# A new order of work in the attention part of a fused image, S4 and routed-transformer kernel

## The chip, the cores and the metric

The kernel runs on one core of one Trainium2 chip. The metric is the device time of one execution in microseconds (us); several executions give a median. One further execution is recorded by the hardware profiler, and all rows below come from it. Engines: PE (TensorE, with PEld for its weight loads), DVE (VectorE), ACT (ScalarE), POOL (GpSimd), and SP, which here only issues DMAs.

## The reference

```python
h = concat([patch_embed(x), txt], axis=1)             # 64 sequences, 144 tokens, 256 wide
h = h + silu(s4_convolution(layernorm(h)))            # along the sequences
y = layernorm(h)                                      # the routed block works on y
w = y @ router_w + router_b
sel = the 17 best tokens of each sequence, in order of place
q, k = rope(heads(rms(y[sel]) @ wq)), rope(heads(rms(y[sel]) @ wk))   # 16 heads of 16
a = softmax(q @ k.T / 4 + mask[sel, sel])             # mask rows picked by token number
x1 = y[sel] + (a @ v) @ wo
x2 = x1 + gelu(rms(x1) @ w1) @ w2
h = h + scatter(x2 * w[sel]) + y * (not above the 18th best weight)
```

All of it is computed in float32, on 64 sequences of 144 tokens. 17 x 64 = 1088 rows take part in the routed block.

## The kernel before, in words

The kernel is written for the five engines by hand: each engine has one list of instructions that it runs in order, and semaphores join them. No scheduler moves anything. The change touches only what comes after the top-17 search, at about 190 us.

From there the work is: the token numbers become one-hot rows in `su` (DVE, four pairs, semaphore `oh`). PE multiplies the tables of cosines and sines by them (`cs`, eight products, evicted by ACT in `rope_columns`). POOL gathers the picked rows of h by 16 indirect DMAs into `h1s`. DVE and ACT write the other result rows, `h0` times a factor plus an offset, nine groups `c` of 8 rows each: ACT those up to `OUT_ACT` = 5, DVE the other four (32 instructions). SP stores each group when it is done, and loads w1 and w2 behind the stores (`rows_out` waits until all have landed; several tiles of the later work lie in `h0`).

The routed rows are worked in four stages, `g` = 0 to 3, of 16 sequences (272 columns). For each stage there are: `routed_statistics`, `routed_deviations`, `routed_factors`, `routed` (the norms of the picked rows, DVE and ACT in turn, and in DVE's `routed` the token weights by L1180); `project` (PE turns the rows, `xt`, by a product with the diagonals that ACT makes in `first_diagonals`, ACT evicts them in `turn`; q and k products, two of each; DVE's rotary step of four instructions for each of the four); `spread_keys` (DVE one half, ACT the other); `values`; `scores` (64 products into four banks); `softmax` and `weights` on DVE around `exps` on ACT; `attend` (256 small products), between whose parts the first half of the w2 products of stage g-1 is issued (`outer`); `heads_out` on DVE; `merge` (the wo products, added on DVE); `second_rms`; `hidden(g-1)` (x2t and the w1 products of the stage before, with the gelu on ACT); `outer(g-1)` (w2) and `back(g-1)` (PE turns the result, DVE adds it, POOL scatters the rows).

The mask of each stage is found by products: `u` (eight products with the mask's rows, `masks` on PE) are evicted into `su[:, 2:4]`, and 128 small ones then pick the columns (`mask`).

The large products go through four PSUM banks in turn. `gemm_plan` lists them in PE's order; a product may start when the one four places ahead of it in the list has been evicted, and `BY_ACT` says which engine evicts it:

```python
plan += project(0) + [("u", s, i) for s in range(SG) for i in range(2)] + [("mask", 0, 0)]
```

The order on PE in a stage is scores(g), project(g+1), values(g+1), hidden(g-1), attend(g), outer(g-1), merge(g), back(g-1). On DVE it is softmax(g), project(g+1), weights(g), spread_keys(g+1), heads_out(g), outer, merge, back. On ACT the four pairs of rope evictions lie around the first statistics: `rope_columns(0)`, then deviation 0 and the scaling of the rows of stage 0, `rope_columns(1)`, the diagonals, `rope_columns(2)` and `(3)`.

Of the kernel before, what the change touches and what calls it, by code (L numbers as in the profile page):

```python
# [24 lines left out]
P = 128  # L25
S = 64
TOK = 144
# [36 lines left out]
OUT_ACT = 5  # L64
RW_ACT = 15
# [10 lines left out]
def gemm_plan():  # L76
# [28 lines left out]
BY_ACT = ("cs", "xt", "v", "x2t", "h")  # L105


def build(nc, a, out):
    with ExitStack() as ctx:
# [96 lines left out]
        def col(name, n=1):  # L206
# [42 lines left out]
            hrow h2row fin va outca outcv outd outd01 mbank h1out poolw""".split()  # L249
# [156 lines left out]
        def _(pe):  # L406
# [109 lines left out]
            def masks():  # L516
# [15 lines left out]
                pe.wait_ge(s["evv"], emptied[use_of[("u", SG - 1, 1)]][1])  # L532
# [119 lines left out]
            values(0)  # L652
            masks()
            for g in range(SG):
                scores(g)
                if g + 1 < SG:
                    project(g + 1)
                    if g >= 1:
                        values(g + 1)

                if g >= 1:
                    hidden(g - 1)
                attend(g)
                if g == 0:
                    values(g + 1)
# [12 lines left out]
        def _(act):  # L678
# [113 lines left out]
            def project(g):  # L792
                if g == 0:

                    act.wait_ge(s["eva"], emptied[use_of[("cs", SG - 1, 1)]][1])
                else:
                    first_diagonals(g)
# [58 lines left out]
            rope_columns(0)  # L856
# [8 lines left out]
            routed_deviations(2)  # L865
            routed_deviations(3)
            routed(1)
            values(0)
            spread_keys(0)
            routed(2)  # L870
            routed(3)
            for g in range(SG):
                if g >= 1:
                    second_diagonals(g - 1)
                if g + 1 < SG:
                    project(g + 1)
                    exps(g)
                    values(g + 1)
                    if g >= 1:
                        feed(g - 1)  # L880
                else:
                    feed(g - 1)
                    exps(g)
                if g + 1 < SG:
                    spread_keys(g + 1)
                if g >= 1:
                    hidden(g - 1)
                second_rms(g)
            second_diagonals(SG - 1)
# [5 lines left out]
        def _(v):  # L895
# [240 lines left out]
            link(v.memset(su[:, 3, :], 0.0))  # L1136
# [36 lines left out]
            def routed(g):  # L1173
# [3 lines left out]
                v.reciprocal(r1[:, q4], rms1[:, q4]).then_inc(s["rms1r"], 1)  # L1177
                for q in range(4 * g, 4 * g + 4):
# [3 lines left out]

            v.wait_ge(s["va"], 1)
            v.wait_ge(s["h1out"], 64)
            for c in range(OUT_ACT, NCH):
                for j in range(CH):
                    q = c * CH + j
                    ins = v.tensor_scalar(h0[:, q, :], h0[:, q, :], vec[:, V_A, q:q + 1], vec[:, V_B, q:q + 1],  # L1188
                                          ALU.mult, ALU.add)
                ins.then_inc(s["outcv"], 1)  # L1190
# [3 lines left out]

            link(v.memset(qT.rearrange("p h t i -> p (h t i)"), 0.0))
            routed_statistics(1)
            routed_factors(1)
            routed_statistics(2)
            routed_statistics(3)

            def mask_rows():
                for g in range(SG):
                    for i in range(2):
                        o = begin(("u", g, i))
                        rows = P if i == 0 else TOK - P
                        v.tensor_copy(su[0:rows, 2 + i, g * NC:(g + 1) * NC], o[0:rows, 0:NC]).then_inc(s["evv"], 1)

                v.wait_ge(s["evv"], emptied[use_of[("mask", 0, 0)] - 4][1])
                v.memset(bank(("mask", 0, 0))[:, 0:NC], 0.0).then_inc(s["mbank"], 1)

            def mask():
                o = begin(("mask", 0, 0))
                v.tensor_copy(msk, o[:, 0:NC].rearrange("p (q k) -> p q k", q=NQ)).then_inc(s["evv"], 1)
                v.wait_ge(s["evv"], emptied[use_of[("mask", 0, 0)]][1])

            def project(g):
# [5 lines left out]
                for h in range(2):  # L1222
                    for w in ("q", "k"):
                        o = begin((w, g, h))
                        if g == 0 and h == 0 and w == "q":

                            v.wait_ge(s["eva"], emptied[use_of[("cs", SG - 1, 1)]][1])
                        TT(tmp[:, 0], o[:, 0:NC], cs[:, 0, c0], ALU.mult)
# [20 lines left out]
            def softmax(g):  # L1249

                v.wait_ge(s["sc"], g + 1)
                if g >= 1:
                    v.wait_ge(s["pv"], g)
                p4 = pr.rearrange("p q c i -> p (q c) i")[:, :, 0:KSEL]
# [53 lines left out]
            def outer(g):  # L1308

                if g == 0:  # L1310

                    rows_out(v)
                    link(v.memset(yT.rearrange("p h t i -> p (h t i)"), 0.0))
                for h in range(2):
                    o = begin(("y", g, h))
                    if g >= 1:
                        v.wait_ge(s["gemm"], use_of[("yt", g - 1, 3)] + 1)
                    v.tensor_copy(yT[:, h, :, 0:KSEL], o[:, 0:NC].rearrange("p (t i) -> p t i", t=SQ)).then_inc(s["evv"], 1)
# [230 lines left out]
```

## Time and profile before

| | us |
|---|---|
| median of three runs (lowest, highest) | 430.56 (430.19, 437.21) |
| the profiled execution, and its span | 434.55, 432.3 |
| DVE's first softmax instruction of stages 0, 1, 2, 3 | 252.56, 287.13, 330.35, 372.38 |
| busy: PE, DVE, ACT, POOL | 290.1, 297.7, 196.5, 127.8 |

The times in the table's third line are places on the span's clock, which begins at the first instruction. "Idle before" in a row of the timeline says how long that engine had stood and what ended the wait; "issue" means a wait for nothing that the profile shows.

### The profile page before, as it was taken

To read this page: it belongs to the slowest core of one execution; us is meant where nothing else is said; L and a number is where in the kernel's file an instruction comes from. 1 tells how busy PE (TensorE), PEld (TensorE's weight loads), DVE (VectorE), ACT (ScalarE), POOL (GpSimd) and SP (SyncE) were. 2 spreads that over 40 slices of the span, in tenths; PEclk is the share of its full clock that TensorE was granted. 3 is DMA by queue.
4 is the path that set the end of the run, shared out by engine and by line. 5 is a ranking of instruction groups with operands and counts; after the bars stand their busy time and mean duration, and the time that the engine had idled before them with its cause. 6 is when DMAs were issued, how large, how long until landed. Compare 5 with 4: busy or idle time off the path is not lost.

```text
span 432.3 us, 9073 instructions
## 1 busy us (share of the span) xinstructions
PE 290.1 (67%) x3656; PEld 234.3 (54%) x3656; DVE 297.7 (69%) x774; ACT 196.5 (45%) x476; POOL 127.8 (30%) x134
## 2 busy tenths in 40 slices
PE   0058999349992000469489674588999799899890
PEld 0036778349991000349366364366687568668670
DVE  1892869837657999889897669768449935845312
ACT  1150405657875777594546230544705460540510
POOL 0850405520004998927519200000003000300303
PEclk9997999859997555586695997889999999989996
DMA  8999705803209892199950030000000000000000
GB/s 245 303 263 242 141 8 223 361 2 117 86 3 269 231 383 91 33 244 356 371 196 0 2 100 4 0 2 0 2 3 29 0 2 2 27 3 2 27 2 26
DMA packets 10834, 47.50 MB, mean 110 GB/s; under 512 B 3196, under 2 KB 6439, under 8 KB 7591
## 3 DMA queue, kind: packets, MB, share of 16 engines
q1 hardware_dynamic: 7737, 24.84, 19.6%
q10 hardware_dynamic: 944, 10.49, 7.9%
q0 software_dynamic: 2112, 11.61, 6.9%
q8 instruction: 29, 0.48, 0.5%
q14 instruction: 12, 0.10, 0.1%
HBM read 26.80 MB, written 21.10 MB: 111 GB/s over the span
## 4 chain that ended last, share of the span: by engine, by line
PE 44%; DVE 35%; ACT 7%; DMA 7%; issue 5%; SPq 1%; POOL 1%; DVEq 0%; ACTq 0%; POOLq 0%
PE psum L472 9%; PE psum L638 7%; DMA work<-in_b 7%; PE psum L627 6%; DVE st L1064 5%; PE psum L411 5%; PE psum L608 3%; DVE vec L907 3%; DVE st L1021 2%; DVE h L1188 2%; PE psum L593 2%; DVE work L1230 2%; PE psum L525 2%; DVE work L1232 2%; ACT h L816 1%
## 5 line engine op out<-in xcount | busy, mean ns | idle before, releaser
L1467 POOL DMA_INDIRECT out_rows<-work,small x16 | 15.9, 991 | 171.4 <-DVE work L1328 168.1
L472 PE MATMUL psum<-work 64*64 64x72 f32 x1024 | 39.7, 334 | 12.4 <-DVE work L1050 12.4
L472 PEld LDWEIGHTS psum<-work 64*64 64x64 f32 x1024 | 39.5, 213 | 12.7 <-issue 12.7
L1423 POOL TENSOR_TENSOR work<-h,rwb 128x1024 f32<-128x1024 f32 x15 | 34.7, 2342 | 31.2 <-DVE h L1055 31.2
L411 PE MATMUL psum<-work 128*128 128x256 f32 x96 | 27.0, 438 | 23.0 <-DMA work<-in_img 23.0
L627 PE MATMUL psum<-h 128*128 128x272 f32 x128 | 33.1, 414 | 6.3 <-ACT h L779 6.3
L411 PEld LDWEIGHTS psum<-work 128*128 128x128 f32 x96 | 20.3, 219 | 28.4 <-DMA work<-in_img 23.0
L779 ACT ACTIVATE work<-psum 128x256 f32<-128x256 f32 (+1 forms) x40 | 15.0, 383 | 42.4 <-PE psum L565 31.0
L1055 DVE TENSOR_TENSOR h<-h,work 128x1152 f32<-128x1152 f32 x16 | 21.6, 1357 | 18.0 <-ACT work L733 17.9
L638 PE MATMUL psum<-h,work 128*128 128x272 f32 x128 | 32.7, 402 | 0.0
L478 PE MATMUL psum<-vec,ident 128*64 128x72 f32 x4 | 0.7, 342 | 46.8 <-DVE vec L1079 46.8
L627 PEld LDWEIGHTS psum<-h 128*128 128x128 f32 x128 | 24.6, 197 | 13.9 <-ACT h L779 8.4
L749 ACT ACTIVATE work<-work 128x256 f32<-128x256 f32 x60 | 24.2, 404 | 11.7 <-POOL work L1423 11.7
L478 PEld LDWEIGHTS psum<-vec,ident 128*64 128x64 f32 x4 | 0.5, 219 | 47.0 <-DVE vec L1079 47.0
L638 PEld LDWEIGHTS psum<-h,work 128*128 128x128 f32 x128 | 23.3, 189 | 4.6
L1280 DVE TENSOR_SCALAR work<-psum,small 128x136 f32<-128x136 f32 x16 | 4.6, 354 | 30.2 <-PE psum L593 30.2
L726 ACT ACTIVATE work<-h,vec 128x256 f32<-128x256 f32 x35 | 17.6, 587 | 16.4 <-DVE vec L1010 16.4
L1021 DVE BATCH_NORM_STATS2 st<-h 128x6 f32<-128x256 f32 x72 | 24.2, 410 | 0.1
L565 PE MATMUL psum<-work 128*128 128x256 f32 x64 | 19.8, 450 | 5.9 <-DVE work L1230 5.9
L779 ACT ACTIVATE h<-psum 128x272 f32<-128x272 f32 (+1 forms) x48 | 17.7, 394 | 13.5 <-PE psum L627 10.4
L1412 POOL TENSOR_SCALAR work<-h,vec 128x256 f32<-128x256 f32 x29 | 16.5, 582 | 24.5 <-DVE vec L1010 24.5
L1064 DVE BATCH_NORM_STATS2 st<-h 128x6 f32<-128x256 f32 x72 | 23.6, 415 | 0.0
(250 smaller groups left out, 718.5 us busy)
## 6 DMA issues: line engine op xcount, KB each, us to landing
out_rows<-h SPq DMA_DIRECT2D x18, 512.0 KB, 6.8
h<-in_txt ACTq DMA_DIRECT2D x8, 512.0 KB, 21.2
h<-in_txt SPq DMA_DIRECT2D x8, 512.0 KB, 17.5
work<-in_img ACTq DMA_DIRECT2D x1, 1536.0 KB, 8.0
work<-in_img SPq DMA_DIRECT2D x1, 1536.0 KB, 20.9
h<-in_w SPq DMA_DIRECT2D x1, 1024.0 KB, 5.0
work<-in_w SPq DMA_DIRECT2D x1, 1024.0 KB, 5.3
work<-in_wT SPq DMA_DIRECT2D x1, 768.0 KB, 13.6
```

Of the source, the lines that this page charges most:

```text
L411: mm(embedded(j), img[:, k, j, :], wT[:, k, :], start=(k == 0), stop=False)
L472: ins = mm(o, toep[h, ch // UCH % UHELD, :, ch % UCH], xn[h, :, ch], start=True, stop=True)
L565: ins = mm(o[:, 0:D], xT[:, c, i * P:(i + 1) * P], wsm[:, 2, c, :], start=(c == 0), stop=(c == 1))
L627: ins = mm(o[:, 0:NC], w1[:, c, f * P:(f + 1) * P], x, start=(c == 0), stop=(c == 1))
L638: ins = mm(o[:, 0:NC], w2[:, f, h * P:(h + 1) * P], hT[:, f, :], start=(f == 0), stop=(f == FC - 1))
L726: ins = fn(xn[:, q, :], h0[:, q, :], ACT.Identity, bias=vec[:, V_B, q:q + 1], scale=vec[:, V_R, q:q + 1])
L749: ins = fn(rw_products[:, q, :], rw_products[:, q, :], ACT.Identity, accum_out=vec[:, V_W, q:q + 1])
L779: fn(dst, src, func).then_inc(s["eva"], 1)
L1021: ins = v.bn_stats(st[:, c * CH + j, :], h0[:, c * CH + j, :])
L1055: TT(group(h0, n), group(h0, n), group(xn, n), ALU.add).then_inc(s["add"], 1)
L1064: ins = v.bn_stats(st[:, q, :], h0[:, q, :])
L1423: pool.tensor_tensor(rw_products[:, p, :], h0[:, p, :], row1(rwb[:, :], RW_TILE), ALU.mult).then_inc(s["rwprod"], 1)
```

## The change

It changes the order on four engines and moves some small work; no product and no formula changes.

- ACT evicts all eight rope products first, then does the deviation and scaling of stage 0, and evicts the eight `u` and the mask product, which DVE did before.
- On PE the mask products stand behind q and k of stage 0, and the values of stage 0 behind the scores.
- In stages 1 and 2 PE does `hidden(g-1)` right behind the scores, and `project(g+1)` behind `attend(g)`. DVE does `weights(g)` right behind `softmax(g)`, and the rotary step of the next stage behind `heads_out(g)` and the first half of the w2 result.
- DVE writes 16 of its 32 output rows (`OUT_EARLY` = 7) where it wrote all, and the other 16 behind the rotary step and the statistics of stages 0 and 1.
- Statistics, factors and scaling of stages 1, 2 and 3 come later, spread over the stages; the token weights (L1180) become a function of their own behind the second half of the w2 result.
- POOL zeroes `su`'s last part, `qT`, `oT` and `yT`, which DVE did (semaphores `zero` and `yzero`), and scales w1 behind `own_part(0)` and behind the landing of the stores.

```diff
@@ gemm_plan
-    plan += project(0) + [("u", s, i) for s in range(SG) for i in range(2)] + [("mask", 0, 0)]
+    first = project(0)
+    plan += first[:8] + [("u", s, i) for s in range(SG) for i in range(2)] + [("mask", 0, 0)] + first[8:]
     for s in range(SG):
+        if s >= 1:
+            plan += hidden(s - 1) + outer(s - 1)[:1]
         if s + 1 < SG:
             plan += project(s + 1)
         if s >= 1:
-            plan += hidden(s - 1) + outer(s - 1)
+            plan += outer(s - 1)[1:]
...
-BY_ACT = ("cs", "xt", "v", "x2t", "h")
+BY_ACT = ("cs", "xt", "v", "x2t", "h", "u", "mask")
@@ PE
             project(0)
-            values(0)
             masks()
             for g in range(SG):
                 scores(g)
-                if g + 1 < SG:
-                    project(g + 1)
-                    if g >= 1:
-                        values(g + 1)
-
-                if g >= 1:
+                if g == 0:
+                    values(0)
+                if g == 0:
+                    project(1)
+                else:
                     hidden(g - 1)
                 attend(g)
-                if g == 0:
+                if 1 <= g < SG - 1:
+                    project(g + 1)
+                if g + 1 < SG:
                     values(g + 1)
@@ ACT
+            def mask_parts():
+
+                act.wait_ge(s["zero"], 1)
+                for g in range(SG):
+                    for i in range(2):
+                        rows = P if i == 0 else TOK - P
+                        empty(("u", g, i), su[0:rows, 2 + i, g * NC:(g + 1) * NC], bank(("u", g, i))[0:rows, 0:NC])
...
+            for g in range(SG):
+                rope_columns(g)
             routed_deviations(0)
             routed(0)
-            rope_columns(1)
             first_diagonals(0)
-            rope_columns(2)
-            rope_columns(3)
+            project(0)
+            mask_parts()
+            spread_keys(0)
+            empty(("mask", 0, 0), msk, bank(("mask", 0, 0))[:, 0:NC].rearrange("p (q k) -> p q k", q=NQ))
             routed_deviations(1)
-            project(0)
...
             for g in range(SG):
                 if g >= 1:
                     second_diagonals(g - 1)
+                    if g + 1 < SG:
+                        first_diagonals(g + 1)
+                    feed(g - 1)
+                exps(g)
+                if g >= 1:
+                    hidden(g - 1)
                 if g + 1 < SG:
                     project(g + 1)
...
+                if g <= 1:
+                    routed_deviations(g + 2)
                 second_rms(g)
+                if g <= 1:
+                    routed(g + 2)
@@ DVE
-            link(v.memset(su[:, 3, :], 0.0))
...
+            out_rows(OUT_ACT, OUT_EARLY)
             routed_statistics(0)
             routed_factors(0)
             routed(0)
...
             project(0)
-            link(v.memset(oT.rearrange("p q h b i -> p (q h b i)"), 0.0))
-            routed_factors(2)
-            routed_factors(3)
-            mask_rows()
+            v.wait_ge(s["eva"], emptied[use_of[("mask", 0, 0)] - 4][1])
+            v.memset(bank(("mask", 0, 0))[:, 0:NC], 0.0).then_inc(s["mbank"], 1)
             spread_keys(0)
-            routed(1)
-            mask()
+            routed_statistics(1)
+            out_rows(OUT_EARLY, NCH)
+            routed_factors(1)
             for g in range(SG):
                 softmax(g)
+                if g <= 1:
+                    if g == 0:
+                        routed(1)
+                    routed_statistics(g + 2)
+                weights(g)
                 if g == 0:
-                    routed(2)
-                    weights(g)
...
+                    project(1)
+                    spread_keys(1)
                 heads_out(g)
                 if g >= 1:
-                    outer(g - 1)
+                    outer(g - 1, 0)
+                if 1 <= g < SG - 1:
+                    project(g + 1)
+                    spread_keys(g + 1)
+                if g >= 1:
+                    outer(g - 1, 1)
+                token_weights(g)
                 merge(g)
                 second_rms(g)
+                if g <= 1:
+                    routed_factors(g + 2)
+                    routed(g + 2)
                 if g >= 1:
                     back(g - 1)
@@ POOL
+            pool.wait_ge(s["w72"], 1)
+            pool.memset(su[:, 3, :], 0.0)
+            pool.memset(qT.rearrange("p h t i -> p (h t i)"), 0.0)
+            pool.memset(oT.rearrange("p q h b i -> p (q h b i)"), 0.0).then_inc(s["zero"], 1)
...
+            own_part(0)
+            rows_out(pool)
+            pool.memset(yT.rearrange("p h t i -> p (h t i)"), 0.0).then_inc(s["yzero"], 1)
             pool.wait_ge(s["w1load"], 16)
             for c in range(2):
                 ins = pool.tensor_scalar(w1[:, c], w1[:, c], lnw[:, 2 + c:3 + c], None, ALU.mult)
...
-            for g in range(SG):
+            for g in range(1, SG):
                 own_part(g)
-            rows_out(pool)
```

## Rows read from the trace of the kernel before

**Rows 1.** The page, part 4: shares of the chain by engine.

```profile
PE 44%; DVE 35%; ACT 7%; DMA 7%; issue 5%; SPq 1%; POOL 1%; DVEq 0%; ACTq 0%; POOLq 0%
```

**Rows 2.** Busy time by stage: stretch, PE, PEld, DVE, ACT, POOL, clock, DMA.

```profile
252.56:287.13 34.57, 22.70 (x384) 18.25 (x384) 27.97 (x78) 10.97 (x22) 0.00 (x0) 0.80 0.10 32
287.13:330.35 43.22, 38.52 (x486) 31.05 (x487) 29.11 (x69) 20.91 (x50) 1.20 (x2) 1.00 0.01 1
330.35:372.38 42.03, 37.53 (x476) 29.53 (x475) 28.04 (x68) 17.69 (x39) 4.28 (x5) 1.00 0.03 9
372.38:400.72 28.34, 25.22 (x347) 19.33 (x346) 16.01 (x33) 8.75 (x15) 2.55 (x3) 0.94 0.03 11
400.72:432.30 31.58, 18.86 (x88) 14.95 (x88) 7.48 (x19) 7.06 (x17) 7.83 (x8) 0.88 0.05 18
```

**Rows 3.** Timeline 186 to 220: start, us, engine, line, operation, idle before.

```profile
191.06 0.96 DVE L1136 MEMSET work<- 128x1088 f32 x1 [0.40 <-PE psum L491]
...
195.34 10.55 DVE L1188 TENSOR_SCALAR h<-h,vec 128x256 f32<-128x256 f32 x32
...
205.14 0.62 PE L513 MATMUL psum<-work 128*128 128x272 f32 x2
...
207.97 0.30 ACT L765 ACTIVATE small<-small 128x4 f32<-128x4 f32 x1 [6.01 <-DVE small L911]
...
209.18 2.06 ACT L774 ACTIVATE work<-work,small 128x256 f32<-128x256 f32 x4
...
211.66 1.24 PE L512 MATMUL psum<-work 128*128 128x272 f32 x2 [5.90 <-ACT work L779]
...
218.22 2.12 PE L558 MATMUL psum<-work 128*128 128x272 f32 x8 [0.47 <-ACT work L779]
```

**Rows 4.** Timeline 220 to 253, the rest of the lead-in.

```profile
225.66 5.67 POOL L1450 TENSOR_SCALAR h<-h,small 128x1024 f32<-128x1024 f32 x2 [13.25 <-DMA h<-in_w]
...
226.00 1.06 DVE L1232 TENSOR_TENSOR work<-work 128x272 f32<-128x272 f32 x1
...
236.53 0.78 PE L525 MATMUL psum<-work 128*128 128x272 f32 x2
...
242.44 0.62 PE L526 MATMUL psum<-work 128*16 128x272 f32 x2
...
248.18 0.71 PE L537 MATMUL psum<-work 128*17 128x17 f32 x66 [2.40 <-issue]
...
252.56 1.29 DVE L1255 TENSOR_TENSOR work<-psum,s4in 128x1088 f32<-128x1088 f32 x1 [3.15 <-PE psum L580]
```

**Rows 5.** Timeline of stages 0 and 1, single steps.

```profile
256.94 0.43 DVE L1180 CUSTOM_DVE_ANT_0 st<-work,rwb 128x256 f32<-128x256 f32 x1
...
278.32 6.74 PE L608 MATMUL psum<-work 128*128 128x256 f32 x16 [5.35 <-DVE work L1283]
...
292.14 0.44 DVE L1228 TENSOR_TENSOR work<-psum,work 128x272 f32<-128x272 f32 x1 [1.07 <-PE psum L558]
...
299.84 1.29 DVE L1265 TENSOR_REDUCE s4v<-work 128x64 f32<-128x1088 f32 x1
...
305.37 2.22 DVE L1247 TENSOR_SCALAR h<-work,small 128x272 f32<-128x272 f32 x8
...
311.18 0.76 PE L593 MATMUL psum<-work 17*32 17x34 f32 x64
...
318.31 1.16 DVE L1280 TENSOR_SCALAR work<-psum,small 128x136 f32<-128x136 f32 x4 [10.71 <-PE psum L593]
...
323.03 0.42 DVE L1295 TENSOR_TENSOR work<-psum,work 128x256 f32<-128x256 f32 x1 [0.42 <-PE psum L608]
```

**Rows 6.** Busy time by stretch, as in rows 2, around changes of the clock.

```profile
277.40:284.20 6.80, 5.88 (x14) 4.72 (x15) 2.93 (x11) 0.60 (x1) 0.00 (x0) 0.52 0.00 0
376.40:379.80 3.40, 1.33 (x6) 0.82 (x5) 2.18 (x3) 3.37 (x6) 0.00 (x0) 1.00 0.00 0
379.80:383.20 3.40, 3.40 (x9) 2.52 (x9) 3.33 (x3) 1.09 (x4) 0.00 (x0) 0.54 0.00 0
```

More of the change, by code:

```diff
@@ L64 @@
 OUT_ACT = 5
+OUT_EARLY = 7
 RW_ACT = 15
@@ L1177, in routed, with token_weights @@
                 v.reciprocal(r1[:, q4], rms1[:, q4]).then_inc(s["rms1r"], 1)
+            def token_weights(g):
+                q4 = slice(4 * g, 4 * g + 4)
                 for q in range(4 * g, 4 * g + 4):
@@ L1181, in routed, with out_rows @@
                 v.tensor_scalar(wsel[:, q4], wsel[:, q4], rbias, None, ALU.add)
+            def out_rows(first, last):
+                for c in range(first, last):
+                    for j in range(CH):
+                        q = c * CH + j
+                        ins = v.tensor_scalar(h0[:, q, :], h0[:, q, :], vec[:, V_A, q:q + 1], vec[:, V_B, q:q + 1],
+                                              ALU.mult, ALU.add)
+                    ins.then_inc(s["outcv"], 1)
             v.wait_ge(s["va"], 1)
             v.wait_ge(s["h1out"], 64)
[L1185 to L1190, printed above, removed]
+            out_rows(OUT_ACT, OUT_EARLY)
             routed_statistics(0)
@@ L1193, in _ @@
             routed(0)
[L1195 to L1201, printed above, removed]
-                for g in range(SG):
[L1203 to L1214, printed above, removed]
             def project(g):
@@ L1253, in softmax @@
                     v.wait_ge(s["pv"], g)
+                else:
+                    v.wait_ge(s["eva"], emptied[use_of[("mask", 0, 0)]][1])
                 p4 = pr.rearrange("p q c i -> p (q c) i")[:, :, 0:KSEL]
@@ L1306, in second_rms, with outer @@
                 v.reciprocal(rr2[:, 4 * g:4 * g + 4], rms2[:, 4 * g:4 * g + 4]).then_inc(s["rms2r"], 1)
[L1308 to L1318, printed above, removed]
+            def outer(g, h):
+                if g == 0 and h == 0:
+                    v.wait_ge(s["yzero"], 1)
+                o = begin(("y", g, h))
+                if g >= 1:
+                    v.wait_ge(s["gemm"], use_of[("yt", g - 1, 3)] + 1)
+                v.tensor_copy(yT[:, h, :, 0:KSEL], o[:, 0:NC].rearrange("p (t i) -> p t i", t=SQ)).then_inc(s["evv"], 1)
             def back(g):
@@ L1330, in _ @@
             project(0)
[L1331 to L1334 removed]
+            v.wait_ge(s["eva"], emptied[use_of[("mask", 0, 0)] - 4][1])
+            v.memset(bank(("mask", 0, 0))[:, 0:NC], 0.0).then_inc(s["mbank"], 1)
             spread_keys(0)
[L1336 to L1337 removed]
+            routed_statistics(1)
+            out_rows(OUT_EARLY, NCH)
+            routed_factors(1)
             for g in range(SG):
                 softmax(g)
[L1340 to L1350 removed]
+                if g <= 1:
[3 more added lines that the diff above has]
+                weights(g)
+                if g == 0:
+                    project(1)
+                    spread_keys(1)
                 heads_out(g)
                 if g >= 1:
[L1353 removed]
+                    outer(g - 1, 0)
+                if 1 <= g < SG - 1:
+                    project(g + 1)
+                    spread_keys(g + 1)
+                if g >= 1:
+                    outer(g - 1, 1)
+                token_weights(g)
                 merge(g)
                 second_rms(g)
+                if g <= 1:
+                    routed_factors(g + 2)
+                    routed(g + 2)
                 if g >= 1:
                     back(g - 1)
[L1358 removed]
+            for h in range(2):
+                outer(SG - 1, h)
             back(SG - 1)
@@ L1446, in _ @@
                                         bounds_check=S * TOK - 1, oob_is_err=False).then_inc(s_gath[q], 16)
-            pool.wait_ge(s["w1load"], 16)
-            for c in range(2):
-                ins = pool.tensor_scalar(w1[:, c], w1[:, c], lnw[:, 2 + c:3 + c], None, ALU.mult)
-            link(ins)
-            pool.sem_inc(s["wready"], 1)
             def own_part(g):
@@ L1460, in own_part @@
                 ins.then_inc(s["own"], 1)
-            for g in range(SG):
+            own_part(0)
+            rows_out(pool)
+            pool.memset(yT.rearrange("p h t i -> p (h t i)"), 0.0).then_inc(s["yzero"], 1)
+            pool.wait_ge(s["w1load"], 16)
+            for c in range(2):
+                ins = pool.tensor_scalar(w1[:, c], w1[:, c], lnw[:, 2 + c:3 + c], None, ALU.mult)
+            link(ins)
+            pool.sem_inc(s["wready"], 1)
+            for g in range(1, SG):
                 own_part(g)
-            rows_out(pool)
             for q in range(NQ):
```

31 lines of the change are left out of this document (4 added, 27 removed).

## The prediction

> **What bounds the kernel now.** I read the chain of work that ended last first: TensorE (PE) holds 44% of it, VectorE (DVE) 35%, ScalarE (ACT) 7% [rows 1]. No engine bounds the whole; so I cut the attention part at the starts of the four softmaxes and asked for busy time by stage [rows 2]. From softmax 1 on PE is busy 38.5 of 43.2, 37.5 of 42.0 and 25.2 of 28.3 us at full clock, DVE 29.1, 28.0 and 16.0: these stages are PE-bound, and DVE's 14 us of waits in each cost nothing. Then the timeline of the lead-in, from DVE's first one-hot rows to softmax 0 at 252.56: there neither is full, and engines wait in turn [rows 3, 4]. Two places stand out. ACT sits 6.01 us until DVE has finished 32 output rows (10.55 us, 0.33 each) and the statistics behind them; PE then sits 5.90 us on a rope eviction that ACT holds behind that wait [rows 3].
>
> **Lead-in, part by part.** The zeroing of su goes from DVE (0.96 [rows 3]) to GpSimd (POOL), which waits for the token numbers then: the one-hots and the rope products start 1.0 earlier. 16 of 32 output rows wait: DVE is through at about 194.4+5.3=199.7 instead of 205.9, and if the first gathers have landed by some 203 the statistics no longer come last. But the deviation now stands behind all eight rope evictions on ACT. PE's last rope product before its stall was issued at 205.14, two per 0.46 us (estimate from that row's 0.62 for two overlapping). Started 1.0 earlier (0.5 at the higher clock), the four pairs that were stalled end at 205.3+1.8=207.1, evicted at 207.6, against 207.97 for the deviation now: only 0.4 gained. From it to q and k: 1.2 to the row scaling, 2.1 for that [rows 3], 1.3 diagonals, 1.7 evictions: 213.9 instead of 218.22. PE will just have waited, and came back from such a wait at the half level (the clock part, below): q0 takes 2.0, DVE's first rotary step starts at 215.9, and four of 1.93 (a quarter of the 7.70 between the starts at 292.14 and 299.84 [rows 5]) end at 223.6. Now the step starts at 221.3 behind statistics 2 and 3 and has POOL in its way [rows 4].
>
> The eight mask products stand behind k1: PE is free at about 220.5; the first two take 3.2 (estimate), six take (243.06-236.53)/6=1.09 each [rows 4], so 230.2, and 230.8 after ACT's eviction; now 243.5 (243.06 and 0.45 for the eviction, an estimate). From there to softmax 0 it is 252.56-243.5=9.0 now, with a stretch of 2.40 in which PE only fetches [rows 4]; less the two small DVE steps on that path, 8.7. Softmax 0 starts at 239.5, **13.0 earlier**. Beside it: DVE waits 3.9 us for the fifth mask part's eviction (behind that wait are the bank's memset, the spread, statistics 1 and the late rows), then 227.5+0.3+2.2+2.2+5.3+0.9=238.4. That is only 1.1 under 239.5; a later mask makes it the last. ACT's eight evictions and its spread (3.4) end at 234.2, before scores at 235.8: free. Bounds: clock back one step earlier and no fetch stretch, 234.5; all mask parts at the half level, 243.
>
> **SP and POOL.** SP stores the rows in order and loads w1 and w2 behind them, so two late groups of rows push both loads. Now the last row is done at 205.9 and POOL starts scaling w1 19.8 later, at 225.66 [rows 3, 4], with the stores queued up; after the change the last row is done at 237.5, w1 is there between 249 (stores not queued, estimate) and 257, and is scaled (5.67) by 263 at the latest. The first w1 product comes at 279: hidden by 16 us, and that is what a longer delay would have to use up. y's zeroing on POOL waits for the same stores and is not wanted before 297. But the scaling leaves rotary step 0, where two DVE products took 1.06 (shown) and 1.35 instead of 0.44 [rows 4], and lands on weights 0 and rotary step 1: 1.5 counted there, bounds 0 and 3.0. The Trainium skill, SBUF — State Buffer, section "SBUF: two separate sides", says that a DVE operation with two SBUF inputs and a GpSimd operation that reads SBUF take the shared port pair in turn, each for its whole instruction. This trace agrees in part: by that the first product would have waited for the end of POOL's first half at about 228.5, and it ended at 227.06. By the rule alone stage 0 would be up to 4.2 longer than by the rows. POOL's three memsets lie in its wait ahead of the gathers: nothing, and at most three times 0.96 if they hold up DVE's top-24.
>
> **Stage 0 (34.57 now).** Softmax 3.95; the exponent now stands behind values 0 on ACT, whose products stand behind the scores, so it ends at +7.1; weights 5.53 [rows 5] to +12.6; rotary step and contention 9.2; spread 2.2 [rows 5]; heads 2.35 (twice 1.16); token weights 2.1 (four products and reads as in [rows 5], and one small step); merge 3.45; second norm 0.5; factors 1.4: 33.9, so **-0.7**. If the merge runs at the half level (6.74 for 16 products after a wait of 5.35 [rows 5] against 3.6 at full clock), +3.
>
> **Stages 1 and 2.** This is where I see it given back. Now DVE does the next rotary step (7.70), while PE does x2t and the first w1 products; after attention only heads, y, merge and back remain: 318.31 to 330.35 [rows 5]. After the change DVE waits for attention with nothing to do, and the rotary step and the spread stand behind it. Stage 2 at full clock from softmax 2: exponent +5.2, weights +10.75 (w1 products +10.9); attention with the w2 products 7.0 (311.2 to 318.2) +18; heads 2.35, y 0.45; the last xt, its eviction, q0: 2.0, +22.8; rotary 7.7, +30.5; the last values product and the second half of w2 (4.0) let y follow at +34.9, 2.2 after the spread; token weights +37.0; merge, norm and back 7.3 (323.03 to 330.35 [rows 5]) and 0.2 more: 44.5, against 42.03. Stage 1 has more: ACT does the scaling of routed rows (2.1), two sets of diagonals and the feed before the exponent, so w1 ends at +14.2 instead of +10.9; factors 3 cost 1.4: 49.2 against 43.22.
>
> **The clock.** Rows at either level: after 5.35 us of no product the granted clock was at the half level (0.52, of 2.4 GHz and 1.2 GHz) for 6.80 us; after 3.40 us with 1.33 busy it was 0.54 for the next 3.40 [rows 6]. In stages 1 to 3 now such a wait comes only once [rows 2]. After the change PE stands 5 and 3 us around x2t before w1, and some 3 us before q (estimates from the sums above). I take one such period ahead of w1 in each stage: +2.5 in stage 1, +2.0 in stage 2 (half of 5 and 4 us of product time), and 0.5 before each q. Bounds: 0; and also w2 and merge at half, +7 per stage. Stages 1 and 2: 52.2 and 47.0, **+9.0 and +5.0**.
>
> **Stage 3 and the end.** No rotary step; the wait ahead of w1's second half, and the half level after it, are there now as well [rows 6]. Token weights 3 lie between y and merge: **+2.0**. The last 31.58 us [rows 2] have the same order: 0.
>
> Sum: -13.0-0.7+9.0+5.0+2.0=+2.3. The profiled execution took 434.55, its span 432.3 and 2.25 around it; it would be 436.8. The median of the runs is 430.56, 4.0 under the profiled one; I put the change on the median: **432.8 us**. Two per cent, 8.6 us, is about what a measurement can tell (the three runs lie 7.0 apart).
>
> **Rivals.** (1) The clock stays full: DVE-paced products keep PE busy enough, as in 287 to 372, where the clock was 1.00 with PE waiting in turns [rows 2]. Then -5.5, and -2.6 in the lead-in: 424.7; 422 if the fetch stretch goes too. (2) Stages 1 and 2 keep their length: the 13 us are all kept, 430.56-13.0-0.7+2.0=419, if DVE's 14 us of waits per stage hold the rotary step after all. Against it: in the new order nothing of DVE's can run during attention, since heads stands in front. (3) Slower: after the wait before q, PE stays at the half level through values, which come one per 1.93 us and then fill it, so w2's second half takes 7.9 instead of 3.95 in stages 1 and 2, and merge 0 runs as at 278.32: +3.9+3.9+3, 443.6. It decides from the point where w2 ends after DVE's spread, and it does so already (2.2 us). For: the fall after 1.33 of 3.40 busy. Against: one full stretch brought the clock back. (4) POOL holds each DVE product with two inputs until its own scaling is through, so that weights 0 and rotary step 1 lose its whole 5.67 and not 1.5: 437.0. Against it: 1.06 [rows 4]. The page cited above would have it so. (5) The change doesn't do what it says: the late rows or the mask's place in ACT's queue become last, and softmax 0 starts at 246: 439.
>
> **How the numbers follow.** Forecast (427 to 439) 0.50; rival 1 0.17; rival 2 0.07; rival 3 0.19; rival 4 0.04; rival 5 0.03. Range 421 to 444: it takes in rival 1 with its bound and rival 3, and leaves out rival 2 and the far tails. Faster than 421.9: rival 2 and under half of rival 1, 0.14; slower than 439.2: rival 3 and a bit of 5 and of the forecast, 0.22; between, 0.64.
>
> **What the new profile would show.** Deviation 0 at 207.6, q at 213.9, the last mask part's eviction at 230.8, softmax 0 at 239.5; softmax 1 about 273, 2 about 325, 3 about 372; in stages 1 and 2 DVE idle 7 us before heads, and the half level just ahead of w1. If softmax 0 is at 239.5 and the later stages are not longer than 43 us, my order of DVE after attention is wrong; if the half level never comes, rival 1 holds; if y waits over 4 us for w2, rival 3.

## The result, and the profile after

The changed kernel takes 428.79 us (median of 20 runs, 423.14 to 433.37); the kernel before, run beside it, 431.04 (20 runs, 427.83 to 437.21). The ratio is 0.9923, interval 0.9896 to 0.9951: 3.3 us faster, where I had forecast 2.3 slower. The profiled execution of after took 431.94 (span 430.10), above its median. Some executions run slower at a lower granted clock; the ratios leave these out, the medians do not.

Busy time by stretch in after: from the token numbers to softmax 0 (the lead-in), stages 0 to 3 (the last up to its second-norm reciprocal), and the tail. Columns as in [rows 2]: PE, PEld, DVE, ACT, POOL, granted clock, DMA.

```profile
188.49:237.96 49.47, 38.92 (x495) 30.49 (x496) 31.97 (x121) 26.10 (x64) 18.43 (x20) 0.83 0.57 183
237.96:270.12 32.16, 24.33 (x399) 19.75 (x397) 29.85 (x85) 15.51 (x36) 9.34 (x7) 0.89 0.37 117
270.12:321.60 51.48, 44.31 (x484) 35.42 (x485) 32.99 (x95) 24.72 (x58) 5.08 (x9) 0.87 0.00 1
321.60:365.80 44.20, 38.29 (x478) 29.94 (x477) 29.85 (x78) 18.42 (x42) 6.52 (x6) 1.00 0.03 9
365.80:395.27 29.47, 25.78 (x347) 19.28 (x346) 17.42 (x41) 8.74 (x15) 2.54 (x3) 0.94 0.03 10
395.27:430.10 34.83, 21.69 (x88) 17.07 (x88) 7.66 (x19) 7.28 (x17) 7.83 (x8) 0.78 0.05 17
```

Beside [rows 2], softmax 0 comes 14.6 earlier, stage 0 is 2.4 shorter, and stages 1, 2, 3 and the tail are 8.3, 2.2, 1.3 and 3.1 longer: -2.2 on the span. The same stretches of before are 65.33, 34.57, 43.22, 42.03, 28.16 and 31.76 when cut at the same instructions. The place at which the token numbers are ready lies between 185.65 and 191.77 in the runs of this study, so stretches are compared below, not places. One part of the change lies ahead of it: POOL's three memsets now run beside DVE's top-24 search. From the first step of that search to the token numbers it is 7.25 us in the two kernels without the memsets (before and e2) and 7.92 to 7.94 in the twelve with them, so 0.67 us is lost there.

Timeline of after, single steps of the search, the lead-in and stages 1 and 2:

```profile
183.41 1.00 POOL L1445 MEMSET work<- 128x1088 f32 x1 [0.15 <-POOL work L1440]
183.53 0.96 DVE L1111 TENSOR_SCALAR work<-work 64x144 f32<-64x144 f32 x1
...
208.26 0.29 ACT L769 ACTIVATE small<-small 128x4 f32<-128x4 f32 x1
...
216.19 4.28 PE L562 MATMUL psum<-work 128*128 128x272 f32 x16 [0.47 <-ACT work L783]
...
217.74 0.44 DVE L1224 TENSOR_TENSOR work<-psum,work 128x272 f32<-128x272 f32 x1 [7.97 <-PE psum L562]
...
230.15 0.39 ACT L783 ACTIVATE work<-psum 16x272 f32<-16x272 f32 x1 [0.62 <-PE psum L530]
...
234.92 0.57 PE L541 MATMUL psum<-work 128*17 128x17 f32 x50 [2.37 <-issue]
...
237.96 1.29 DVE L1253 TENSOR_TENSOR work<-psum,s4in 128x1088 f32<-128x1088 f32 x1
...
269.90 2.06 ACT L778 ACTIVATE work<-work,small 128x256 f32<-128x256 f32 x4
271.87 1.26 ACT L838 ACTIVATE work<-ident,s4v 128x128 f32<-128x128 f32 x4
...
272.40 3.75 PE L621 MATMUL psum<-work 128*128 128x128 f32 x16 [3.26 <-ACT work L838]
...
276.70 10.11 PE L631 MATMUL psum<-h 128*128 128x272 f32 x32 [0.56 <-ACT h L783]
...
293.86 1.16 DVE L1278 TENSOR_SCALAR work<-psum,small 128x136 f32<-128x136 f32 x4 [9.09 <-PE psum L597]
...
311.14 0.42 DVE L1192 CUSTOM_DVE_ANT_0 st<-work,rwb 128x256 f32<-128x256 f32 x1
...
320.26 2.02 PE L621 MATMUL psum<-work 128*128 128x128 f32 x16 [1.80 <-ACT work L838]
...
323.28 3.96 PE L631 MATMUL psum<-h 128*128 128x272 f32 x16 [1.00 <-ACT h L783]
```

Beside POOL's first memset a DVE step (L1111) takes 0.96, where the same step took 0.29 in before. In the lead-in DVE stands 7.97 us ahead of rotary step 0, and its first softmax follows its own work without a wait. At the start of stage 1 ACT scales the rows of set 2 (L778) and only then makes the diagonals (L838) for which PE has stood 3.26 us; the products behind that wait, x2t (L621) and the first of w1 (L631), run at the half of PE's two clock levels: the granted clock is 0.50 from 272.4 to 280.1, and x2t takes 3.75 against 2.02 in stage 2 of the same trace, where the granted clock is 1.00. DVE idles 9.09 ahead of heads, and the token weights (L1192) lie between y and merge.

### The profile page after: what moved, and what is told of

It is laid out like the page before. It is cut to its first block, busy times and chain, and to the rows that moved or that the text cites. A ratio compares the mean times of both kernels' runs of the same rounds, so it can differ in the third digit from the quotient of the medians.

```text
span 430.1 us, 9070 instructions
## 1 busy us (share of the span) xinstructions
PE 293.1 (68%) x3656; PEld 237.9 (55%) x3656; DVE 288.6 (67%) x761; ACT 200.2 (47%) x485; POOL 134.2 (31%) x138
## 4 chain that ended last, share of the span: by engine, by line
PE 50%; DVE 30%; DMA 7%; ACT 6%; issue 5%; SPq 1%; POOL 1%; DVEq 0%; ACTq 0%; POOLq 0%
PE psum L476 9%; PE psum L631 9%; PE psum L642 7%; DMA work<-in_b 7%; DVE st L1073 5%; PE psum L415 5%; DVE vec L916 3%; PE psum L562 3%; DVE st L1030 2%; PE psum L569 2%; PE psum L597 2%; PE psum L621 2%; PE psum L516 2%; PE psum L517 2%; DVE work L1293 1%
## 5 line engine op out<-in xcount | busy, mean ns | idle before, releaser
L783 ACT ACTIVATE work<-psum 128x256 f32<-128x256 f32 (+2 forms) x48 | 18.3, 386 | 68.8 <-PE psum L569 29.8
L1475 POOL DMA_INDIRECT out_rows<-work,small x16 | 16.9, 1058 | 86.5 <-DVE work L1324 83.3
L415 PE MATMUL psum<-work 128*128 128x256 f32 x96 | 27.0, 439 | 23.6 <-DMA work<-in_img 23.6
L631 PE MATMUL psum<-h 128*128 128x272 f32 x128 | 37.5, 456 | 5.9 <-ACT h L783 5.9
L631 PEld LDWEIGHTS psum<-h 128*128 128x128 f32 x128 | 27.9, 222 | 14.8 <-ACT h L783 7.8
L1460 POOL TENSOR_SCALAR work<-work,small 128x256 f32<-128x256 f32 x16 | 9.9, 631 | 58.3 <-ACT work L778 58.0
L763 ACT ACTIVATE h<-h,vec 128x256 f32<-128x256 f32 x40 | 19.8, 586 | 5.3 <-DVE vec L1089 5.3
```

The costliest lines, as they stand in the source:

```text
L415: mm(embedded(j), img[:, k, j, :], wT[:, k, :], start=(k == 0), stop=False)
L631: ins = mm(o[:, 0:NC], w1[:, c, f * P:(f + 1) * P], x, start=(c == 0), stop=(c == 1))
L763: ins = fn(h0[:, q, :], h0[:, q, :], ACT.Identity, bias=vec[:, V_B, q:q + 1], scale=vec[:, V_A, q:q + 1])
L783: fn(dst, src, func).then_inc(s["eva"], 1)
```

## Experiments

Theory A, the reason that the prediction gives: the new order of stages 1 and 2 gives the lead-in's gain back. Theory B: the small work that was moved into the stages does (routed statistics, factors and scalings; token weights). Theory C: the clock does.

**The old order alone put back** (label e1).

```diff
@@ PE, stages 1 to 3 (ACT, DVE and gemm_plan likewise)
-                    hidden(g - 1)
-                attend(g)
-                if 1 <= g < SG - 1:
-                    project(g + 1)
+                    project(g + 1); values(g + 1); hidden(g - 1)
+                attend(g)
```

> The lead-in and stage 0 of the changed kernel, with stages 1 to 3 in the order of before on PE, DVE and ACT; the routed statistics, factors, scalings and the token weights stay where the change put them. Theory A (the new order of stages 1 and 2 is what costs: rotary step and spread behind the attention, DVE idle ahead of heads): stage 1 falls from 51.5 to 43 to 45 us and stage 2 from 44.2 to 42 to 44, the time is about 419 us. Theory B (the routed work and the token weights that now lie inside the stages cost the time): stages 1 and 2 stay near 50 and 44, the time is about 427. Theory C (the half clock level at the start of stage 1 costs it, whatever the order): PE's x2t or q and k products behind softmax 1 run at the half level again, stage 1 is 47 to 49, the time about 424.

428.59 us (10 runs), 0.9975 of before, interval 0.9928 to 1.0021: no faster than after (0.9923). Its stages 1 and 2, and four steps at the start of stage 1:

```profile
272.34:323.18 50.84, 41.27 (x473) 32.78 (x474) 32.87 (x94) 24.60 (x58) 5.08 (x9) 0.90 0.01 1
323.18:366.52 43.34, 39.19 (x487) 31.02 (x487) 29.64 (x77) 18.89 (x42) 6.52 (x6) 1.00 0.03 9
```

```profile
272.12 2.06 ACT L777 ACTIVATE work<-work,small 128x256 f32<-128x256 f32 x4
...
274.09 1.26 ACT L837 ACTIVATE work<-ident,s4v 128x128 f32<-128x128 f32 x4
...
275.79 3.75 PE L548 MATMUL psum<-work 128*128 128x128 f32 x16 [4.42 <-ACT work L793]
...
280.07 6.04 PE L560 MATMUL psum<-work 128*128 128x272 f32 x16 [0.53 <-ACT work L782]
```

Theory A falls: with the old order stage 1 is still 50.84. PE waits 4.42 for the diagonals behind the scaling, then xt takes 3.75 and q and k 6.04; in stage 1 of before, by its timeline, they were

```profile
288.28 2.02 PE L546 MATMUL psum<-work 128*128 128x128 f32 x16 [1.22 <-ACT work L790]
290.84 3.97 PE L558 MATMUL psum<-work 128*128 128x272 f32 x16 [0.53 <-ACT work L779]
```

**The new order alone, in the kernel before** (e2; the same edit the other way round).

> The kernel before with the new order of stages 1 to 3 alone; its lead-in, stage 0, routed work and token weights are left as before. Theory A: softmax 0 stays at 252.5, stage 1 grows from 43.2 to 48 to 51 and stage 2 from 42.0 to about 44, the time is 438 to 441 us. Theory B: the stages keep 43 and 42 us, the time is 430 to 432. Theory C: stage 1 grows only if PE's granted clock is at the half level in its x2t and w1 products; without that the time is about 434 (2.2 in stage 2, 1 to 2 in stage 1).

434.55 us, 1.006 (0.9998 to 1.0122). Lead-in and stages 1 and 2:

```profile
186.65:248.02 61.37, 44.15 (x513) 32.93 (x512) 50.69 (x183) 32.48 (x79) 30.52 (x34) 0.86 0.56 194
...
281.25:326.63 45.38, 40.37 (x487) 32.45 (x488) 29.27 (x68) 20.75 (x51) 1.21 (x2) 0.96 0.01 1
326.63:370.20 43.57, 38.77 (x474) 30.91 (x474) 28.26 (x68) 17.36 (x38) 4.29 (x5) 0.96 0.03 9
```

The order costs 2.2 and 1.5 us, not 8 to 10, and part of that may be the clock (0.96, and 1.00 in [rows 2]). The lead-in, not touched here, took 61.37 against 65.33 in [rows 2]'s execution, at a clock of 0.86 and 0.79: the gain of after's 49.47 is 12 to 16, by which execution one takes.

**Without the token weights** (e3).

```diff
-                    link(v.tensor_tensor_reduce(junk_v, gs[:, q], rwb[:, :], ...))
-                v.tensor_scalar(wsel[:, q4], wsel[:, q4], rbias, None, ALU.add)
+                v.tensor_copy(wsel[:, q4], rbias.to_broadcast([P, 4]))
```

> The changed kernel without the four products with the router's row per stage: every token weight is the bias alone, so the output is weighted wrongly. Theory B: these 2.1 us per stage lie on the path between y and merge in all four stages, the time is about 421 us. Theory A: in stages 1 to 3 the merge products on PE end later than the token weights, so at most the 0.4 us by which DVE is late there is won, and in stage 0 up to 2; 427 to 429. Theory C: no change but what the clock does, 427 to 430.

422.3 us, 0.9799 (0.9683 to 0.9914): theory B's number. Its stages are quoted in the expectation of e5, below.

**Products that keep PE busy** (e4).

```diff
@@ PE hidden(g), behind begin(("x2t", g, 0)): 12 for g = 0, 5 for g = 3
+                            mm(o[:, 0:D], ident[:, :], rwb[:, :], start=True, stop=True)
```

> The changed kernel with products that nobody reads on PE in two waits: 12 of 128x256 ahead of x2t 0, where PE stands 3.26 us behind the scores of stage 1, and 5 ahead of x2t 3 at the start of the tail. They go to the bank of the next x2t product, which overwrites them. Theory C: the clock stays at its full level through x2t 0 and the w1 products of stage 1 (271 to 282), which take 2.0 and 8 us instead of 3.75 and 10.1, and w1 of the tail takes 7.7 instead of 9.8; the time is 422 to 425 us. Theories A and B: the clock stays too, but DVE's wait ahead of heads only gets shorter by what the attention comes earlier, and the rotary step behind it takes most of it again: under 2 us, 427 to 429.

427.44 us (4 runs, 422.42 to 432.86), 0.9821 (0.9661 to 0.9981): too wide to tell it from after. Stage 1 and the tail, and PE at the start of stage 1:

```profile
271.97:321.52 49.55, 43.33 (x505) 34.57 (x504) 32.97 (x95) 24.59 (x58) 5.08 (x9) 1.00 0.01 2
...
395.17:428.30 33.13, 20.30 (x98) 16.67 (x98) 7.65 (x19) 7.06 (x17) 7.83 (x8) 0.88 0.05 18
```

```profile
270.92 5.45 PE L622 MATMUL psum<-rwb,ident 128*128 128x256 f32 x24
276.21 1.95 PE L625 MATMUL psum<-work 128*128 128x128 f32 x16
278.71 3.97 PE L635 MATMUL psum<-h 128*128 128x272 f32 x16 [0.55 <-ACT h L787]
282.90 3.97 PE L635 MATMUL psum<-h 128*128 128x272 f32 x16 [0.22 <-ACT h L787]
```

The clock is full through stage 1 now, and the stage is 1.9 us shorter. That is not the whole price of the clock, because the idle products delay the work behind them: x2t starts 4.24 us behind softmax 1, and 2.28 in after. At the full level x2t takes 1.95 instead of 3.75, and w1 8.16 from its start to its end instead of 10.11. So the clock costs after's stage 1 3.75 us, and the idle products give 2.0 of it away again. Without the clock stage 1 would be at 47.7 (an estimate: 51.48 less 3.75), still 4.5 over before. Theory C explains under half of the 8.3. In the tail the idle products won nothing that shows: 33.13, against 32.1 to 32.2 in seven kernels without them.

**Token weights moved into DVE's waits, none left out** (e5).

```diff
@@ DVE
             routed(0)
+            token_weights(0)
...
+                if g >= 1:
+                    token_weights(g)
                 heads_out(g)
...
-                token_weights(g)
                 merge(g)
```

> The changed kernel, all of its work kept: token weights 0 stand in DVE's wait ahead of rotary step 0 and token weights 1 to 3 ahead of heads, where DVE waits for the attention. Theory B1 (the token weights cost because they lie between y and merge, late in a stage): what leaving them out won (the kernel without them had stages of 31.7, 48.6, 42.9, 26.5 and a tail of 32.2 us) is won here too, the time is 421 to 424 us. Theory B2 (they cost DVE time wherever they stand): no gain, 427 to 430.

421.57 us, 0.9739 (0.9685 to 0.9793). Stages 1 to 3 and the tail:

```profile
270.26:318.81 48.55, 41.55 (x484) 33.70 (x485) 33.25 (x95) 24.50 (x58) 5.11 (x9) 0.93 0.01 1
318.81:361.77 42.96, 37.70 (x477) 29.96 (x477) 30.16 (x77) 18.40 (x42) 5.39 (x6) 1.00 0.03 9
361.77:388.26 26.49, 23.55 (x347) 18.23 (x346) 17.68 (x41) 8.76 (x15) 2.55 (x3) 1.00 0.03 11
388.26:420.40 32.14, 18.85 (x88) 14.95 (x88) 7.65 (x19) 7.06 (x17) 7.83 (x8) 0.87 0.05 19
```

B1 holds: same work, other place, 7.2 us less than after, and every stage is within 0.3 of the kernel that leaves the token weights out. DVE is as busy as in after (33.25 and 32.99 in stage 1). But not all of the 7.2 can be read from the stages, because the clock differs between the profiles where nothing was edited. Stages 1 and 3 of l1, whose edit (below) is in the lead-in:

```profile
267.54:317.42 49.88, 42.02 (x484) 33.51 (x485) 33.01 (x95) 24.51 (x58) 5.12 (x9) 0.93 0.00 1
...
361.69:389.48 27.79, 24.11 (x347) 18.18 (x346) 17.41 (x40) 8.74 (x15) 2.54 (x3) 1.00 0.03 11
```

At the same clock as in e5 (0.93, 1.00, 1.00) stages 1 to 3 are 1.0 to 1.3 (by l1 to l4), 1.2 and 1.3 longer with the token weights between y and merge; with 0.3 in stage 0 that is some 4 us. The rest of the difference to after's own profile is the clock, and whether the place of the token weights has a part in that is not shown.

**Routed work of sets 2 and 3 off the ends of stages 0 and 1** (e6).

```diff
@@ DVE
             routed(0)
+            routed_statistics(1); routed_statistics(2)
             project(0)
+            routed_factors(1); routed_factors(2)
@@ ACT
             project(0)
+            routed_deviations(1); routed_deviations(2)
...
+                if g == 1: routed(3)
                     project(g + 1)
+                    if g == 0: routed(2); routed_deviations(3)
                     values(g + 1)
...
-                if g <= 1: routed_deviations(g + 2)
                 second_rms(g)
-                if g <= 1: routed(g + 2)
```

> The changed kernel with the routed work of sets 2 and 3 off the ends of stages 0 and 1: statistics 1 and 2 in DVE's wait ahead of rotary step 0, their deviations on ACT behind its evictions of xt 0, factors 1 and 2 behind rotary step 0; ACT scales set 2 and 3 where it waits for values 1 and behind the gelus of stage 1. The token weights stay. Theory B (ACT's scaling and the steps around it, between the second norm and the diagonals, hold up x2t and xt of the next stage, PE waits 3 to 5 us and is at the half clock level behind it): stage 0 is 29 to 31 us, stage 1 falls from 51.5 to 46 to 47.5, the time is 422 to 425. Theory A (the order of stages 1 and 2): stage 1 stays over 49, the time is 426 to 429.

425.54 us, 0.9858 (0.9807 to 0.991). Stages 0 and 1, and PE's first product of stage 1 with ACT's diagonals:

```profile
238.98:270.58 31.60, 25.13 (x401) 20.83 (x401) 28.71 (x77) 16.71 (x38) 12.58 (x11) 0.84 0.33 108
270.58:315.15 44.57, 39.68 (x487) 31.27 (x488) 30.71 (x85) 23.05 (x56) 3.47 (x6) 1.00 0.01 1
```

```profile
270.02 1.28 ACT L838 ACTIVATE work<-ident,s4v 128x128 f32<-128x128 f32 x4 [0.24 <-DVE s4v L1308]
270.57 2.02 PE L621 MATMUL psum<-work 128*128 128x128 f32 x16
```

The diagonals follow the second norm at once, x2t does not wait, the clock stays full: stage 1 loses 6.9 us, of which 3.75 are the clock's price in after and 3.2 the delay itself. (Stage 0, expected at 29 to 31, is 31.60, and the time lies just above the 422 to 425 expected.)

**Both, in the new and in the old order** (e7, e8).

> Both of the two edits above in the changed kernel, with the changed order of stages 1 and 2. Theory B: stages 0 to 3 are 28 to 30, 45, 43 and 26.5 us and the tail 32, the time is 415 to 418. Theory A: 422 or more.

> As the kernel above, with stages 1 to 3 in the order of before. By the kernel before with the new order alone (stages 1 and 2 of 45.4 and 43.6 us against 43.2 and 42.0) the old order is worth 2 to 4 us: 412 to 416. Theory A taken at its full price (8 to 10 us in stages 1 and 2) would have it 6 us or more under the kernel above.

New order: 418.44 us, 0.97 (0.9657 to 0.9743); stages 0 to 2:

```profile
241.37:273.63 32.26, 25.68 (x401) 21.31 (x402) 27.25 (x69) 16.55 (x38) 12.98 (x11) 0.82 0.31 98
273.63:316.59 42.96, 39.02 (x487) 31.21 (x488) 30.96 (x84) 22.59 (x54) 3.45 (x6) 1.00 0.01 1
316.59:361.16 44.57, 39.04 (x474) 30.76 (x474) 30.10 (x78) 17.29 (x38) 4.29 (x5) 0.96 0.03 9
```

The time lies just above the 415 to 418 expected: stage 2 is 44.57 and not 43, at a clock of 0.96, and stage 0, expected at 28 to 30, did not fall although DVE is busy 2.6 less than in after. The clock there is 0.82 and POOL is busy 13.0; which of them holds it was not tried. Old order: 419.41 us in four runs from 410.67 to 422.31, too wide for an interval; stages 1 and 2 were 43.23 and 43.69. So the order is worth little beside the moved work, and which order is better with both edits stays open. The two edits add up (7.2 and 3.3 alone, 10.4 together), and the kernel with both beats before and after. In stage 1 the account closes: 51.48 in after, 47.7 without the clock's price, 44.57 with the routed work moved (e6), 42.96 with the token weights moved as well (e7), and 43.22 in before.

**The lead-in, one part at a time undone in after** (l1 to l4).

```diff
@@ l1: all rows of DVE early
-OUT_EARLY = 7
+OUT_EARLY = 9
@@ l2: ACT's old order of rope evictions
-            for g in range(SG):
-                rope_columns(g)
-            routed_deviations(0)
-            routed(0)
-            first_diagonals(0)
+            rope_columns(0); routed_deviations(0); routed(0)
+            rope_columns(1); first_diagonals(0); rope_columns(2); rope_columns(3)
@@ l3: mask parts and mask evicted by DVE, behind rotary step 0
-BY_ACT = ("cs", "xt", "v", "x2t", "h", "u", "mask")
+BY_ACT = ("cs", "xt", "v", "x2t", "h")
@@ l4: values 0 ahead of the mask products (PE, ACT, gemm_plan)
             project(0)
+            values(0)
             masks()
```

> The changed kernel with all 32 of DVE's output rows where they were before, ahead of statistics 0. By the prediction's account DVE is through with them 5.3 us later, at about 206, and statistics 0 end at about 209, 1 us behind the last rope eviction: the deviation and all behind it move by 1 us. The late rows no longer end DVE's list ahead of softmax 0. Softmax 0 comes 0 to 1 us later, from 49.5 to 50 after the token numbers. Rival: the late rows are what wins (DVE's wait for the gathers was filled with them), then 3 to 5 us are lost.

> The changed kernel with ACT's rope evictions in the order of before: one pair, then deviation and scaling 0, a pair, the diagonals, two pairs. By the prediction's account only 0.4 us of the path to deviation 0 hangs on this, and with the late rows ahead of it the deviation could even come earlier (at 203.6 instead of 208.3); what comes later is PE's rope products, which stand for the scaling, and the rotary factors, which rotary step 0 waits for. Softmax 0 0 to 2 us later. Rival: this order is the main gain (a PE wait of 5.9 us taken away): 4 to 6 us later.

> The changed kernel with the eight mask parts and the mask evicted by DVE again, behind rotary step 0; the products stay behind q and k. DVE then has the evictions until 230.7, the spread until 233, statistics 1 until 235, the late rows until 240.3, mask and factors until 241.7: softmax 0 3 to 4 us later. Rival: the engine of these evictions is indifferent, under 1 us.

> The changed kernel with the products of values 0 where they were before, between q, k and the mask products. They take PE 3.7 us at the full and 7.4 at the half level, and all mask products come so much later: softmax 0 4 us later; in stage 0 exponent 0 no longer waits on ACT behind them, which gives back up to 1.5. Rival: PE's mask products are paced by something else than PE (ACT's evictions), under 2 us.

They took 429.04 (0.9929, 0.9881 to 0.9976), 427.93 (0.9838, 0.9737 to 0.9939), 434.19 (0.9978, 0.9924 to 1.0031) and 435.48 us (1.0103, 1.0058 to 1.0148). The lead-in of l1; of l2 with its stage 0; of l3; of l4:

```profile
185.65:234.93 49.28, 39.30 (x495) 30.23 (x494) 34.17 (x121) 26.53 (x64) 25.27 (x23) 0.83 0.69 239
```

```profile
188.76:235.51 46.75, 38.31 (x495) 29.51 (x494) 33.17 (x121) 26.36 (x65) 18.65 (x20) 0.85 0.61 198
235.51:270.09 34.58, 27.21 (x400) 22.30 (x400) 29.62 (x84) 14.87 (x34) 9.36 (x7) 0.80 0.32 103
```

```profile
187.97:241.73 53.76, 43.05 (x510) 32.98 (x509) 35.63 (x130) 22.77 (x55) 18.47 (x20) 0.84 0.53 171
```

```profile
190.34:245.71 55.37, 43.52 (x510) 33.07 (x508) 32.04 (x120) 28.08 (x69) 18.41 (x20) 0.85 0.51 167
```

Against after's 49.47 (48.4 to 49.6 in e1, e3 and e4, whose lead-ins are the same): the late rows are worth nothing; the rope evictions first lose 2.7 rather than win, though stage 0 took that back in l2 (34.58 against 32.16, at a lower clock); the eviction of the mask by ACT is worth 4.3, and the mask products ahead of the values 5.9 (I had said 4, and up to 1.5 of it given back in stage 0; that is 32.73 in l4 against 32.16, so nothing came back). The two, each undone by itself, sum to 10.2 of the gain of 12 to 16; by the timed ratios against after's they cost 2.4 and 7.8, the same sum. The late rows and the new rope order are what the change does about the two waits that the prediction saw stand out in before (ACT's behind the output rows, PE's on a rope eviction); undone one at a time, neither lost anything. What the rest is made of (less DVE work ahead of rotary step 0 among it) was not tried by itself.

## Why the prediction was wrong

The shape held: softmax 0 much earlier, part of it given back in stages 1 and 2. Every term of the sum ahead of the tail was too pessimistic (predicted, then measured in the profiled execution):

- Lead-in -13.0, -14.6. The deviation came at 208.26 (207.6 predicted), behind token numbers that were 1.3 later; of these 0.67 are POOL's memsets, which I had put at nothing. xt ran at the half level as said, q and k nearly at the full one (4.28 for 16, 3.96 in before), so "q0 takes 2.0" failed. The last mask part was evicted at 230.54 (230.8 predicted); from there to softmax 0 it took 7.4, where I had 8.7, and that is most of the error. What I called fetching is a wait that the profile marks "issue"; it stayed, at 2.37, and what PE does in it is not shown.
- Stage 0 -0.7, -2.4. The exponent ended at +6.3 instead of +7.1, and most other steps were a little shorter than summed. The merge took 3.72, at the full level. POOL's scaling did fall on rotary step 1, as said, and that took 8.9 instead of 7.7; rival 4's 5.67 was not seen.
- Stage 1 +9.0, +8.3. I had 49.2 us without the clock and 3.0 for it. The rows give 47.7 (the estimate above) and 3.75: the half level came ahead of w1, as said.
- Stage 2 +5.0, +2.2. The full-level sum was 44.5, the trace has 44.20 at a granted clock of 1.00. Here the step fails that says "I take one such period ahead of w1 in each stage": PE did stand 1.80 ahead of x2t and 1.00 ahead of w1, but the granted clock stayed full, so 2.5 us were too much. It was 1.00 in eight of the ten other kernels with this order, and 0.96 in e2 and e7.
- Stage 3 +2.0, +1.3. The token weights are all of it: at a clock of 1.00 the stage is 27.8 with them between y and merge (e1, e6, l1, l3) and 26.49 without (e3, e5).
- Tail 0, +3.1: the step "have the same order: 0" holds for the order, not for the clock (0.78 against 0.88). The tail differs between profiles: it is 32.1 to 32.2 in seven of the kernels here (e1, e3, e5, e7, e8, l1, l3) and 34.5 to 34.9 in e6, l2 and l4, with nothing in it edited.

The terms ahead of the tail are 7.5 us better than I had them, which makes -5.2 of +2.3; the tail's swing in this execution leaves -2.2 on the span, and the timed ratio says -3.3. The largest single error, and the step that I name, is **the clock in stage 2**: 2.5 us of loss, none measured. Without that term the sum is -0.2, and the forecast no longer says slower. Next come stage 0 (1.7) and the lead-in (1.6). That 428.79 lies near the forecast all the same is partly luck: the lead-in of before took 65.33 in the profile from which I worked and 61.37 in e2, so a part of the -14.6 is that execution's.

The reason that I gave was wrong too, and my own sum did not bear it out. "This is where I see it given back" named DVE's order after attention. But of the 2.5 us that the full-level sum adds in stage 2, 2.1 are token weights, and in stage 1 the scaling, the diagonals and the feed (3.3), the factors (1.4) and the token weights (2.1) are more than all of the 6.0. On its own figures the small work was the loss, and the order by itself stood at 0.4 us in stage 2 and at nothing in stage 1. The runs agree in the main: e1 and e2 show the order at 1.5 to 3.7 us over both stages, e6 shows the routed work with its clock at 6.9 in stage 1, and e5 the token weights at some 4 us by the stages (7.2 by the medians). Rival 2's 419 us, all of the lead-in's gain kept, was closer to what the change could have been than I thought, though not for rival 2's reason: e7 reaches 418.44 by moving the same small work into waits.

## What to carry to other kernels

When work is taken out of one stretch, ask for each small piece into which wait it goes. Here 2 us of token weights per stage cost next to nothing ahead of heads, where DVE idles 7 to 9, and some 4 us over the kernel between y and merge (7.2 by the medians); 2 us of scaling at a stage's end held up the diagonals, PE's wait grew from 1.2 to over 3, and the products behind it ran at the half level. Put what a filler costs beside what it wins: the idle products of e4 held the clock, and took half of that back by their own time. Undo a change one part at a time before believing which part won: of four lead-in edits two carried 10.2 us, and the other two nothing that the times show. And compare a stage with the same stage of several kernels before you put a difference down to an edit.

## Seen of the hardware

A delay ahead of PE can be paid twice: in e1 a wait of 4.42 us instead of 1.22 came with 3.8 us more for the 32 products behind it, at the half of PE's two levels (1.2 and 2.4 GHz; the granted clock was 0.50 in xt and 0.65 in q and k). The same wait does not always bring the fall: ahead of the tail's x2t PE stood 1.10 us both in after and in l1, and x2t and w1 together took 13.4 us in after and 10.7 in l1.

In l1, where the stores left early, POOL's scaling of w1 fell on DVE's spread, eight products with one input from SBUF and a scalar:

```profile
225.31 4.33 DVE L1243 TENSOR_SCALAR work<-work,small 128x272 f32<-128x272 f32 x8
```

```profile
224.84 5.82 POOL L1468 TENSOR_SCALAR h<-h,small 128x1024 f32<-128x1024 f32 x2 [4.00 <-DMA h<-in_w]
```

The spread took 4.33 instead of 2.18 (after). The Trainium skill, SBUF — State Buffer, section "SBUF: two separate sides", names DVE operations in a two-port mode and those with two SBUF inputs as the ones that GpSimd can block, for a whole instruction. In this trace the longest of the eight took 1.21 us instead of 0.35, less than one of POOL's two halves (2.9): a delay, but not shown as a block for the whole of an instruction.
